# A mixture-of-experts gather in 64-column halves of the PE array, in a new order of the experts' steps

### What is the reference?

```python
h = silu(x @ W_up.T + b_up) @ W_down.T + b_down        # 256 -> 1024 -> 128
q = (h @ W_q.T).reshape(b, t, 2, N_HEADS, D_RETR // 2)
scores, idx = top_k(sim(q, keys), K_PER_HEAD)           # 45 keys a side
sc, pk = top_k(scores_x[:, None] + scores_y[None, :], K_PER_HEAD)
indices = take_along_axis(idx_x * NUM_KEYS + idx_y, pk)
z = einsum('btd,bthkd->bthk', h, down_embed[indices])
z = silu(z * softmax(sc))
out = einsum('bthk,bthkd->btd', z, up_embed[indices])
x = x + tanh(g_ffn) * out
```

### What does the change do?

The gather uses 64-column halves of the array: for each pair of tokens and part, two matmuls with 64 columns of weights and 16 moving columns take the place of one with 128 columns of weights and 32 moving columns, half of whose results were not read. The results fill two banks in place of four. ScalarE's copy goes; VectorE multiplies straight out of PSUM in two halves. In TensorE's program the gather of t+1 comes before the combine of t, and the `take_off` calls move ahead by one place; VectorE's selection and ScalarE's tanh move from the start of the next step into this one.

```diff
-        gather_bank = lambda t: (5, 6, 7, 4) if at(t, B - 1) else (5, 6, 7, 5)
+        gather_bank = lambda t: (5, 6) if at(t, B - 1) else (6, 3)
...
-            def take_z(t, q):
-
-                act.wait_ge(s("z_got_ps"), 4 * t + q + 1)
...
             def experts(t):
-                if there(t):
-                    tanh_act(t)
                 if there(t + 2):
                     silu_up(t + 2, 0)
                     silu_up(t + 2, 1)
@@
                     take_by_k(t + 1)
+                    part_z(t + 1, 1, 2)
+                    part_z(t + 1, 1, 3)
                 if at(t, B - 2):
-                    for part, q in ((1, 2), (1, 3), (2, 2), (2, 3)):
-                        part_z(B - 1, part, q)
-                    for q in range(4):
-                        take_z(B - 1, q)
+                    part_z(B - 1, 2, 2)
+                    part_z(B - 1, 2, 3)
                 if there(t):
                     take_wt(t, 0)
                 if there(t + 1) and not at(t, B - 2):
-                    part_z(t + 1, 1, 2)
-                    part_z(t + 1, 1, 3)
+                    part_z(t + 1, 2, 2)
+                    part_z(t + 1, 2, 3)
                 if there(t):
                     take_wt(t, 1)
-                if there(t + 1) and not at(t, B - 2):
-                    part_z(t + 1, 2, 2)
-                    part_z(t + 1, 2, 3)
-                if there(t + 2):
+                if at(t, -1):
+                    exp_best(1)
+                if at(t, -1):
+                    numbers(1)
+                elif there(t + 2):
                     exp_best(t + 2)
-                if there(t + 1) and not at(t, B - 2):
-                    for q in range(4):
-                        take_z(t + 1, q)
-                if there(t + 2):
+                if there(t + 1):
+                    tanh_act(t + 1)
+                if there(t + 2) and not at(t, -1):
                     numbers(t + 2)
...
-            def top_experts(t):
+            def top_experts(t, meanwhile=lambda: None):
 
                 for h in range(NH):
                     last = dve.max(best[:, h, :], sums[:, h, :, :].rearrange("p a b -> p (a b)"))
                 link(last)
                 dve.tensor_tensor(bshift[:, :, :], best[:, :, :], best[:, :, 0:1].broadcast_to([P, NH, K]), ALU.subtract).then_inc(s("bshift_ready"), 1)
+                meanwhile()
                 for h in range(NH):
                     last = dve.max_index(pick[:, h, :], best[:, h, :], sums[:, h, :, :].rearrange("p a b -> p (a b)"))
...
             def select_z(t):
 
                 dve.wait_ge(s("pick_hi_ready"), t + 1)
-                dve.wait_ge(s("z_got_ready"), 4 * (t + 1))
-                link(dve.tensor_tensor(z_got[:, :, :], z_got[:, :, :], pick_hi[:, :, :], ALU.mult))
+                for half in range(2):
+                    pairs = slice(half * HP, (half + 1) * HP)
+                    dve.wait_ge(s("z_got_ps"), 2 * t + half + 1)
+                    last = dve.tensor_tensor(z_got[:, pairs, :], bank[gather_bank(t)[half]].rearrange("p (j c) -> p j c", c=EC), pick_hi[:, pairs, :],
+                                             ALU.mult)
+                    last.then_inc(s("z_got_read"), 1)
+                dve.wait_ge(s("z_got_read"), 2 * (t + 1))
                 link(dve.tensor_reduce(z_k[:, :], z_got[:, :, :], X, ALU.add))
...
+                if there(t - 1) and not at(t, B - 1):
+                    finish(t - 1)
...
             def experts(t):
                 if there(t):
-                    select_z(t)
                     weights(t, lambda i: mask_k(t, i))
@@
                     top_keys(t + 2)
-                    top_experts(t + 2)
+                    top_experts(t + 2, lambda: first_masks() if at(t, -1) else select_z(t + 1))
                 if at(t, -1):
-                    mask_rows(0)
-                    mask_hi(0)
+                    select_z(0)
+                if at(t, B - 2):
+                    select_z(B - 1)
                 if at(t, B - 1):
-                    finish(t - 1)
-                if there(t) and not at(t, B - 2):
-                    finish(t)
+                    finish(B - 2)
+                    finish(B - 1)
+
+            def first_masks():
+                mask_rows(0)
+                mask_hi(0)
...
-                reuse(pe, "wt_e_ready", 4 * (t - 1) if at(t, B - 1) else 4 * t)
-                for q in range(4):
-                    if q == 3 and not at(t, B - 1):
-                        pe.wait_ge(s("z_got_ready"), 4 * t + 1)
-                    for j in range(QP):
-                        pair = q * QP + j
+                if not at(t, B - 1):
+                    reuse(pe, "wt_e_ready", 4 * t - 2)
+                for half in range(2):
+                    for j in range(HP):
+                        pair = half * HP + j
                         for part in range(3):
-                            last = mm(bank[gather_bank(t)[q]][:, j * 2 * EC:(j + 1) * 2 * EC].rearrange("p (s q c) -> p s q c", q=4, c=4), pick_r[:, pair, :],
-                                      z_part[:, part, :, :, :].rearrange("p q (s j) c -> p s j q c", s=2)[:, :, pair, :, :], start=part == 0, stop=part == 2)
+                            for side in range(2):
+                                cols = slice(side * PAIRS, (side + 1) * PAIRS)
+                                last = mm(bank[gather_bank(t)[half]][cols, j * EC:(j + 1) * EC].rearrange("p (q c) -> p q c", c=4), pick_r[:, pair, cols],
+                                          z_part[:, part, :, side * PAIRS + pair, :], start=part == 0, stop=part == 2)
                     last.then_inc(s("z_got_ps"), 1)
...
                     turn_by_token(t + 1)
+                    take_off(t + 1, 0, 2)
+                    take_off(t + 1, 0, 3)
                 if at(t, B - 2):
-                    for part, q in ((0, 2), (0, 3), (1, 2), (1, 3)):
-                        take_off(B - 1, part, q)
+                    take_off(B - 1, 1, 2)
+                    take_off(B - 1, 1, 3)
                     gather(B - 1)
                 if there(t):
                     scatter(t, 0)
                 if there(t + 1) and not at(t, B - 2):
-                    take_off(t + 1, 0, 2)
-                    take_off(t + 1, 0, 3)
+                    take_off(t + 1, 1, 2)
+                    take_off(t + 1, 1, 3)
                 if there(t):
                     scatter(t, 1)
                 if there(t + 1) and not at(t, B - 2):
-                    take_off(t + 1, 1, 2)
-                    take_off(t + 1, 1, 3)
+                    gather(t + 1)
                 if there(t):
                     combine(t)
-                if there(t + 1) and not at(t, B - 2):
-                    gather(t + 1)
```

More of the change, by code:

```diff
@@ L519, in part_z @@
                 if part == q == 0:
-                    reuse(act, "z_got_ps", 4 * t)
+                    reuse(act, "z_got_ps", 2 * t)
                 act.wait_ge(s(left), 4 * t + q + 1)
@@ L829, in mask_rows @@
                 dve.wait_ge(s("lo_all_in"), 16 * (t + 1))
-                reuse(dve, "z_got_ps", 4 * t)
+                reuse(dve, "z_got_ps", 2 * t)
                 dve.tensor_scalar(pick_r[:, :, :], lo_all[:, :, :], iota_p[:, 0:1], None, ALU.is_equal).then_inc(s("pick_r_ready"), 1)
@@ L1057, in layer_up @@
                     pe.wait_ge(s("ctx_t_ready"), B)
-                reuse(pe, "z_low_ready", 4 * (t - 1))
+                reuse(pe, "z_got_read", 2 * (t - 1))
                 for half in range(2):
@@ L1090, in inner @@
                 if q == 0:
-                    reuse(pe, "z_got_ready", 4 * t)
+                    reuse(pe, "z_got_read", 2 * t)
                 if q >= 2 and there(t + 1):
@@ L1111, in turn_by_token @@
                     pe.wait_ge(s("hp_ready"), 2 * (t + 2))
+                else:
+                    pe.wait_ge(s("y_ready"), B - 2)
                 for i in range(3):
@@ L1134, in scatter @@
                     pe.wait_ge(s("wt_hi_ready"), t + 1)
-                    pe.wait_ge(s("z_got_ready"), 4 * (t + 1))
+                    pe.wait_ge(s("z_got_read"), 2 * (t + 1))
                     if there(t + 1):
```

### What did one profiled run look like?

The page is one execution under the profiler, slowest core; times in us unless marked ns, Lnnn a source line. Parts: engine busy times, 40 slices in busy tenths (PEclk is TensorE's granted clock), DMA queues, the critical chain, the costliest instruction groups (busy, mean ns, idle before and its releaser), DMA issues.

```text
span 480.6 us, 15425 instructions
## 1 busy us (share of the span) xinstructions
PE 396.3 (82%) x6296; PEld 328.3 (68%) x6316; DVE 327.8 (68%) x1152; ACT 210.3 (44%) x452; POOL 46.3 (10%) x56
## 2 busy tenths in 40 slices
PE   0886989988989975387979798998999989967777
PEld 0554768666757863376778697796788787856676
DVE  4877687797676288687638928948958868675510
ACT  1225255535543537155337427447356366364110
POOL 2533033213312000000000000000000000000000
PEclk9996799899889998587789599799799798897597
DMA  7251260000000003310140040050050050040000
GB/s 236 63 148 24 82 187 23 0 16 16 0 0 1 2 2 131 145 80 3 25 166 3 3 189 0 0 187 0 0 187 0 1 186 0 15 173 3 3 15 12
DMA packets 14665, 27.98 MB, mean 58 GB/s; under 512 B 4770, under 2 KB 12964, under 8 KB 13476
## 3 DMA queue, kind: packets, MB, share of 16 engines
q1 hardware_dynamic: 14628, 27.46, 16.7%
HBM read 26.28 MB, written 1.18 MB: 57 GB/s over the span
## 4 chain that ended last, share of the span: by engine, by line
PE 55%; DVE 19%; issue 12%; ACT 10%; DMA 1%; SPq 1%; POOL 1%; ACTq 0%; DVEq 0%; POOLq 0%
PE bank L1158 15%; PE wide L1127 8%; PE wide L1149 8%; PE bank L1076 4%; ACT h_t L506 3%; ACT area L563 2%; PE bank L974 2%; PE wide L957 2%; DVE qk_bits L679 2%; PE bank L929 2%; PE wide L1097 2%; DVE smax L698 2%; ACT L506 2%; DVE area L856 2%; DVE z_k L857 2%
## 5 line engine op out<-in xcount | busy, mean ns | idle before, releaser
L1158 PE MATMUL bank<-up_sb,area 128*128 128x256 f32 x256 | 72.5, 452 | 3.7 <-ACT area L563 3.7
L1158 PEld LDWEIGHTS bank<-up_sb,area 128*128 128x128 f32 x256 | 59.0, 234 | 19.1 <-issue 4.8
L553 ACT ACTIVATE area<-wide 64x256 f32<-64x256 f32 x64 | 24.2, 379 | 71.3 <-PE wide L1127 70.9
L1127 PE MATMUL wide<-area 128*128 128x32 bf16 x1536 | 40.4, 178 | 12.8 <-DVE area L831 9.3
L1127 PEld LDWEIGHTS wide<-area 128*128 128x128 bf16 x1536 | 40.0, 97 | 14.3 <-DVE area L831 9.6
L522 ACT ACTIVATE area<-wide 128x512 bf16<-128x512 f32 x72 | 40.9, 610 | 5.5 <-PE wide L1104 4.8
L1149 PEld LDWEIGHTS wide<-wt_hi,area 64*128 64x128 bf16 x2688 | 35.9, 96 | 10.4 <-issue 6.5
L1149 PE MATMUL wide<-wt_hi,area 64*128 64x16 bf16 x2688 | 37.5, 168 | 5.7 <-issue 3.9
L846 DVE TENSOR_TENSOR area<-lo_hi_k,iota_row 128x2048 bf16<-128x2048 bf16 x32 | 39.0, 1218 | 1.5 <-PE bank L1149 1.5
L957 PE MATMUL wide<-area 128*128 128x512 f32 x64 | 37.0, 711 | 3.1 <-POOL area L386 3.1
L856 DVE TENSOR_TENSOR area<-area,pick_hi 128x1024 f32<-128x1024 f32 x8 | 9.8, 1226 | 42.8 <-ACT area L553 42.8
(11 more groups left out here) (158 smaller groups left out, 723.1 us busy)
## 6 DMA issues: line engine op xcount, KB each, us to landing
area<-lo_scratch SPq DMA_DIRECT2D x8, 2048.0 KB, 7.5
up_sb<-up SPq DMA_DIRECT2D x1, 2048.0 KB, 9.8
x<-x SPq DMA_DIRECT2D x1, 1024.0 KB, 5.9
area<-x_t SPq DMA_DIRECT2D x8, 128.0 KB, 2.0
wup_sb<-w_up_t SPq DMA_DIRECT2D x1, 1024.0 KB, 5.1
down_sb<-down_t SPq DMA_DIRECT2D x1, 1024.0 KB, 5.2
out<-y_out SPq DMA_DIRECT2D x8, 128.0 KB, 7.0
area<-w_kv SPq DMA_DIRECT2D x1, 512.0 KB, 3.8
```

The costliest lines, as they stand in the source:

```text
L1127: last = mm(bank[gather_bank(t)[q]][:, j * 2 * EC:(j + 1) * 2 * EC].rearrange("p (s q c) -> p s q c", q=4, c=4), pick_r[:, pair, :], z_par ...
L1158: last = mm(bank[2][:, 0:D], wt_e[:, c, :], up_sb[:, c, :], start=c == 0, stop=c == EC - 1)
```

### How fast was the old version?

| quantity | value |
|---|---|
| median of 3 runs (lowest to highest) | 482.44 us (479.62 to 485.76) |
| the profiled execution | 482.34 us |
| its span in the trace | 480.6 us |
| PE / PEld busy | 396.3 us (82%) / 328.3 us (68%) |
| DVE busy | 327.8 us (68%) |
| ACT busy | 210.3 us (44%) |
| gather (L1127), PE, 1536 matmuls | 40.4 us |
| scatter (L1149), PE, 2688 matmuls listed | 37.5 us |
| combine (L1158), PE, 256 matmuls | 72.5 us |
| copy of the gathered values (L553), ACT, 64 instructions | 24.2 us |
| selection (L856), DVE, 8 instructions | 9.8 us |
| mean granted TensorE clock | 0.875 of full speed |

### Faster or slower?

Slower: a run takes 10.5% more time than it did.

The changed kernel takes 533.17 us (median of 4 runs, 532.58 to 537.32) against 483.88 us for the kernel before: a ratio of 1.105, with a 95% interval of 1.095 to 1.115. It is slower by about 49 us. The profiled execution took 533.6 us, and its span is 531.9 us.

What follows compares the result with a forecast made beforehand. TensorE was taken to set the pace of the experts' loop, about 34.3 us a tile. Terms of -11, -4 and -2 for the order, +2 for the gather and +2 for code loading sum to -13: 469 us, range 453 to 500.

Steps and rivals of the forecast that it cites:

- The order was to bring 17 us: Gather put ahead of the combine: -11 us in the loop, -4 at the start, perhaps -2 at the last two tiles.
- 11 of idle time in the loop: Before the down projection: copy, selection and tanh lie under the combine, removing 1.8 us of TensorE idling in about six tiles.
- 4 at the start: First masks no longer wait for the ranking's end; the row mask began 6.0 us after the index search, -4 counted.
- 2 in the last two tiles: At the last two tiles, earlier weights give perhaps -2 us.
- Column halves were to overlap: In the gather: 384 half matmuls cost about what 192 cost now, +0 to +0.5 us a tile, +2 in all.
- Longer code was to cost 2 us: Doubled gather instruction stream must be loaded where code is straight; after a 2.77 us stall in one gather, +2 us.
- The strongest way to be wrong: Column halves don't overlap, gather takes some 9.7 us, eight times +4.9 against -15, near 506 us; slower by over 2%: 0.22.

### Why was the prediction wrong?

The prediction was 469 us, and the kernel took 533.17 us. The main cause: the gather in column halves takes 10.9 us in place of 5.1 us for full-width matmuls at the same place and clock, and its 384 extra instructions make the loop reload its code in every step, which costs the scatter another 4.5 us. With the order alone, and the old full-width gather in its new place, the kernel took 468.65 us; the column halves turn that into 533.17.

Point by point:

- **The order was to bring 17 us: 11 of idle time in the loop, 4 at the start, 2 in the last two tiles.** Right in size, in good part by luck. The order alone gave a ratio of 0.971 (0.963 to 0.979), 15.8 us between the medians of 484.40 and 468.65. The start came as reasoned: the first gather begins at 196.94 us in place of 200.18. The looped step fell by 3.0 us, from 34.3 to 31.3, but of the 1.8 us of idle time before the down projection only 0.7 to 1.0 went. Another 1.5 came from a term that the prediction didn't have: the combine, which began at the 0.50 clock before, runs at the full clock behind the gather and takes 7.15 us in place of 8.65. The remaining 0.5 to 0.8 us is not traced to one wait. The last two tiles gave nothing that the traces show (from the end of the looped steps to the end 58.6 us, 58.4 before). In the changed kernel, where the step is 42 us long, the idle time is gone whole.
- **Column halves were to overlap as the scatter's row halves do, so that 384 cost what 192 did.** This step failed. The overlap is real: issued in groups of one half the matmuls took 53.2 ns each, and the kernel 603.42 us; alternating they took 28.3 ns. What failed is the comparison with row halves, which have 128 columns of weights. A row half in the scatter took 13.3 ns at the full clock (129 in 1.72 us) and 14.7 at the 0.50 clock (128 in 1.88 us). An alternating column half took 16.3 ns at the full clock (with the halves in the old order, 560.11 us), not far from it, but 28.3 at the 0.50 clock, where the new gather runs. A column half alone takes 53.2 ns there, twice as long as a full-width matmul with 128 columns (26.6 ns), so two that overlap perfectly still cost twice as much as the one that they replace. The prediction put the gather at +0 to +0.5 us a tile; it measured +5.75 (10.86 against 5.11 us with the order alone).
- **The clock was not in the sum, which priced the gather by matmuls at the full clock.** A full-width gather costs 25.0 ns a matmul at 2.4 GHz (221 in 5.53 us) and 26.6 at the granted clock of 0.50 to 0.57, so its place had hardly a price. The column halves cost 16.3 ns at 2.4 GHz and 28 at 1.2. The new place lies behind the scatter, where the granted clock is at its lower level in every kernel with the new order, with stalls or without. At the full clock they would still have lost: 6.3 us against 4.82.
- **Longer code was to cost 2 us, in straight code alone.** This failed as well. The loop no longer stays loaded: the kernel fetched 68 blocks of instructions in place of 26, and the looped scatter took 10.4 us with stalls in place of 5.9 us without, +4.5 us. Full-width matmuls issued twice, with no column half in the kernel, fetched the same 68 blocks and stalled too (567.05 us). With the scatter cut to a third, which leaves out two of three parts of the activations, the looped scatter stalled no more, 24 blocks were fetched, and the kernel took 474.2 us with the halves in place.
- **The strongest way to be wrong was "halves don't overlap, the gather takes some 9.7 us", 506 us.** Near in size (10.9 us), wrong in mechanism, as alternating halves do overlap, and without the reloading.

In one looped step the sum closes: 42.1 us (385.54 to 427.61) against 31.3 us with the order alone are +10.8, of which the gather is +5.75, the scatter with its stalls +4.5 and the combine +1.4 (8.54 us against 7.15, as it begins at the low clock behind the longer gather); about 0.8 goes off again, the idle time before the down projection that the other kernel still has. Five such steps and the three gathers outside the loop, at +5.2 to +6.2 us each, make some 71 us, and the two profiled spans differ by 70.6 (531.9 and 461.3; the medians by 64.5).

That 64 columns load at one column a cycle, and 128 faster, is argued from the 53.2 ns and from weight loads that show 156 ns for 64 columns and 104 for 128 at that clock, and is not shown: no run changed the loading alone. Why the clock stays at its lower level through a gather that the profile shows as busy is open.

### What carries over to other kernels?

Time a narrower matmul before you count on it, alone and alternating, at the clock of the stretch where it will run: here half the columns cost twice as much alone, and the full-width form, which hardly minds the low clock (25.0 to 26.6 ns), was worth more than the one with less waste (32.6 to 56.6 ns for the two halves). When a forecast comes out in size, check its terms too: the new order brought what was forecast, but half of it in the loop from a combine at a higher clock, which the forecast had not counted. Count the instructions of a loop's body before doubling a group in it; instruction packets in the looped steps and "issue" waits at the same places in each of them were the sign here that the body no longer stayed loaded. When a change joins a new order with a new form, time each alone: here the order was worth 3% and the form cost 14% on top of it (533.17 over 468.65).

### What did the runs show of the hardware?

- A matmul with 64 columns of weights and 16 moving columns took longer alone (53.2 ns at the granted clock of 0.50) than one with 128 and 32 (26.6 ns at 0.50 to 0.57). Two halves that alternate took 56.6 ns together at 0.50, and 32.6 at the full clock.
- TensorE can show full busy time at the 0.50 clock for 10 us on end, in the gather of column halves behind the scatter; the clock rose only in the combine that follows. With the full-width gather, 5.1 us long, the combine had the full clock (1.00).
- A loop of some 1,405 matmuls and weight loads ran with no instruction packets, one of some 1,790 fetched 8 to 9 blocks of 16 KB in every step (18 packets in the 90 us from 380 to 470 us, where a step takes 42).
- Once TensorE's step is 31.3 us, in the kernel with the order alone, the chain of waits leaves TensorE for VectorE's ranking and the broadcast through DRAM:

```profile
374.80 1.70 DMA lo_scratch<-lo_bf
376.51 7.25 DMA area<-lo_scratch
```
